# Two fp16 parts for the gate and first feed-forward products of a graph network's node update

## The chip, the cores and the metric

The kernel runs on one core of one Trainium2 chip. The metric is the device time of one execution in microseconds; the kernel before was timed three times. An execution is one launch of one program that holds all stages.

## The reference, cut to what matters

Two graph layers follow each other on 6250 nodes of 256 features and 206,250 edges. The change touches the first layer's dense part, which is this, for every node row:

```
h    = layernorm(x + attn_out @ O_w + O_b, ln1_w, ln1_b)
ffn  = relu(h @ f1_w + f1_b) @ f2_w + f2_b
h    = layernorm(h + ffn, ln2_w, ln2_b)
gi   = h @ gru_w_ih + gru_b_ih
gh   = h @ gru_w_hh + gru_b_hh
r, z = sigmoid(gi_r + gh_r), sigmoid(gi_z + gh_z)
n    = tanh(gi_n + r * gh_n)
out  = (1 - z) * n + z * h
x    = layernorm(x + out)
```

`attn_out` is the sum over a node's edges of `x1[dst] * x1[src]`; as all edges of a sum share `dst`, it is `x1 * agg`, with `agg` the sum of `x1[src]` from the stage before. The second layer needs `x @ W` and two scalars of each row, the "table". Everything is float32.

## The kernel before

The program has four stages: attention over heads for each tile of 128 rows; counting the edges between tiles and summing `x1` over them (`count_and_sum`); the node update (`update_rows`); weighing and summing for the second layer (`weigh_and_sum`). The last three share one block: each engine runs its part of one stage and goes on to the next with no barrier between.

The node update works on 49 tiles in 7 groups of 7 (`GROUP`, `GROUPS`). A group's steps are these, with the engine that runs each:

- `mult` (VectorE, L886): message row = x1 x agg, into the tile `u_attn`; `attn` (TensorE, L670, then ScalarE, L760): turned, and copied out of PSUM.
- `O` (TensorE, L681), `var1` (VectorE, L867 to L873: add the residual, statistics, mean and variance, epsilon), `rstd1` (GpSimd, L835), `norm1` (VectorE, L878).
- `h1` (TensorE turns the row, L670; ScalarE applies the norm's weight and bias while it empties PSUM, in two halves of 128 features, L767, in `scaled`).
- `f1` (TensorE, L697, `half_matmul`): eight steps for a group: four blocks of 128 hidden features for each half of the group's rows (448 rows a half, `HALF`). A step has a product for each of two chunks of 128 features (`KC`). `relu` (ScalarE, L790).
- `f2` (TensorE, L681, four chunks), `var2`, `rstd2`, `norm2`, and `h2`, as for the first norm.
- `gate`: sixteen such half steps with the GRU weights; `sigmoid` for r and z (ScalarE, L804), `reset` (VectorE, L916 and L919), `tanh` (ScalarE, L811), `blend` (VectorE, L926 to L930), `gru` (TensorE turns the result back, L741; ScalarE copies).
- `var3`, `rstd3`, `norm3`, `xmid` (turned and copied), `table` (TensorE, L681; ScalarE, L825), and stores of both results.

Every engine runs a list of such steps that is written out by hand: `UPDATE_TENSOR`, `UPDATE_SCALAR`, `UPDATE_VECTOR` and `UPDATE_POOL` (L532 to L557). `"f1:0+1"` is step 0 of `f1` of the next group, `"table:2-1"` step 2 of the last one. A list is run once per group, so that three groups are in work at a time. An engine takes its steps strictly in that order; a step that waits holds everything behind it. PSUM has two buffers for turned tiles (`u_tp`), two for `O`, `f2` and `table` together (`u_mo`) and four for the half steps (`u_hf`); a step waits until its buffer's former content has been read. So an `O` step waits for the statistics step that reads the `f2` or `O` step two places before it. `reset` n waits for gates 4n to 4n+3, and the GRU turns 0 to 2 wait for `blend` 0 and 1.

`UpdateWeights` loads the weights. `load_first` is issued in the counting stage (`prefetch["weights"]`); `load_rest` and the second group's rows are issued by SP at the start of the update, in one queue. `fold` (VectorE, L191 to L208) adds the two GRU weight blocks and prepares the table's two extra columns, once, after `norm1` of the last row of group 0.

## Time and profile before

| what | us |
|---|---|
| median of 3 runs | 2316.29 (2315.82 to 2318.16) |
| the profiled execution, its time | 2318.76 |
| its span in the trace | 2316.8 |
| TensorE busy in the span | 2250.7 |
| VectorE / ScalarE / GpSimd busy | 1888.8 / 1115.9 / 721.3 |
| attention and edge lines, about | 0 to 330 |
| counting and summing | 330 to 986 |
| node update | 986 to 1487 |
| weighing and summing | 1487 to 2316.8 |
| one middle group of the node update | 68.37 |

Times inside the trace count from the span's start. "Busy" is the time in which an engine had an instruction under way; a matmul's end is modelled, so what TensorE does is better read from the starts of its rows. A float32 matmul of the program shows as two records. "Granted clock" is the share of full speed (2.4 GHz) that TensorE was given; it has two levels, 1.2 and 2.4 GHz, and a value between is a mean over the stretch.

### The profile page before, as it was taken

What the parts mean: (1) busy time and instruction counts of PE and PEld (TensorE: products, weight loads), DVE (VectorE), ACT (ScalarE), POOL (GpSimd) and SP (SyncE); (2) the same over time, 40 slices, a digit from 0 to 9 for tenths busy, and PEclk for the clock granted to TensorE, in tenths of its full rate; (3) what the DMA queues carried; (4) which work ended last, traced back from release to release, by engine and by line L of the source; (5) the groups of instructions that cost most, each with busy time, mean ns of one, the idle gap of its engine ahead of it and who ended that gap; (6) DMA issues with size and microseconds to landing.
All of it is one profiled execution on the core that took longest, in us unless ns stands there. A gap on an engine that the chain in (4) does not pass through costs nothing.

```text
span 2316.8 us, 46009 instructions
## 1 busy us (share of the span) xinstructions
PE 2250.7 (97%) x16123; PEld 1624.2 (70%) x16123; DVE 1888.8 (82%) x2839; ACT 1115.9 (48%) x2019; POOL 721.3 (31%) x740
## 2 busy tenths in 40 slices
PE   7999969999999999989999999799999999999998
PEld 5777745555555555556666666488888888888887
DVE  8999977777777777577777776699989897989896
...
GB/s 82 46 48 48 36 100 129 131 155 135 129 148 140 129 138 152 153 144 20 80 106 98 65 48 25 70 166 131 106 140 97 132 100 128 99 130 104 124 111 69
DMA packets 416719, 242.86 MB, mean 105 GB/s; under 512 B 333872, under 2 KB 408368, under 8 KB 410320
## 3 DMA queue, kind: packets, MB, share of 16 engines
...
## 4 chain that ended last, share of the span: by engine, by line
PE 83%; DVE 1%; DMA 1%; SPq 0%; issue 0%; ACT 0%; POOL 0%; POOLq 0%; ACTq 0%
PE b_pagg L1574 22%; PE d_acc L2062 11%; PE d_acc L2064 11%; PE d_acc L2063 11%; PE u_hf L697 11%; PE u_mo L681 7%; PE b_pcounts L1585 6%; PE u_tp L670 2%; PE u_tp L741 0%; PE d_acc L2050 0%; DMA u_agg<-agg 0%; DMA e_pair<-in_pairs,e_idx_now 0%; SPq L629 0%; DVE d_weights L1852 0%; DVE d_weights_low L1860 0%
## 5 line engine op out<-in xcount | busy, mean ns | idle before, releaser
L2062 PE MATMUL d_acc<-d_rows_high,d_weights_high 128*128 128x258 f16 x2401 | 658.4, 274 | 9.2 <-DVE d_weights_low L1860 6.3
L2064 PE MATMUL d_acc<-d_rows_high,d_weights_low 128*128 128x258 f16 x2401 | 657.6, 274 | 0.0
L2063 PE MATMUL d_acc<-d_rows_low,d_weights_high 128*128 128x258 f16 x2401 | 657.4, 274 | 0.0
L1574 PE MATMUL b_pagg<-x_parts,b_counts 128*128 128x512 f16 x2401 | 581.5, 379 | 0.0
L1613 ACT CAST b_counts<-b_pcounts 128x784 f16<-128x784 f32 x392 | 318.3, 812 | 296.4 <-PE b_pcounts L1585 293.3
L1946 ACT CAST d_weights_high<-d_weights 128x1792 f16<-128x1792 f32 (+1 forms) x175 | 289.1, 1655 | 314.1 <-DVE d_weights L1852 166.9
L1852 DVE SCALAR_TENSOR_TENSOR d_weights<-d_s_exp,d_t_cap,d_counts 128x896 f32<-128x896 f16 (+1 forms) x343 | 405.3, 1222 | 1.3 <-ACT d_s_exp L1909 1.3
L1860 DVE TENSOR_TENSOR d_weights_low<-d_weights,d_weights_high 128x1792 f16<-128x1792 f32 (+1 forms) x175 | 358.6, 2050 | 53.1 <-ACT d_weights_high L1946 53.1
L1160 DVE TENSOR_TENSOR b_lo_hot<-b_nodes,b_ends 128x1024 bf16<-128x1024 f16 x392 | 273.6, 698 | 115.3 <-PE b_pcounts L1585 112.5
L1574 PEld LDWEIGHTS b_pagg<-x_parts,b_counts 128*128 128x128 f16 x2401 | 213.8, 97 | 194.0 <-issue 1.1
L2062 PEld LDWEIGHTS d_acc<-d_rows_high,d_weights_high 128*128 128x128 f16 x2401 | 235.3, 98 | 40.3 <-issue 10.1
L1585 PEld LDWEIGHTS b_pcounts<-b_key_hot,b_lo_hot 128*128 128x128 bf16 x3136 | 184.7, 99 | 103.5 <-DVE b_key_hot L1160 12.8
L2063 PEld LDWEIGHTS d_acc<-d_rows_low,d_weights_high 128*128 128x128 f16 x2401 | 235.8, 98 | 30.1
L2064 PEld LDWEIGHTS d_acc<-d_rows_high,d_weights_low 128*128 128x128 f16 x2401 | 235.2, 98 | 30.9
L1160 DVE TENSOR_TENSOR b_key_hot<-b_keys,b_ends 128x784 bf16<-128x784 f16 x392 | 221.3, 565 | 0.0
L1585 PE MATMUL b_pcounts<-b_key_hot,b_lo_hot 128*128 128x98 bf16 x3136 | 208.7, 209 | 11.0 <-DVE b_key_hot L1160 11.0
L2031 POOL TENSOR_TENSOR d_y<-d_y,d_xmid 128x256 f32<-128x256 f32 x42 | 74.7, 1812 | 421.7 <-ACT d_y L1956 421.7
L1485 POOL COPY b_ends<-edge_ends 128x128 f16<-128x128 f16 x98 | 41.0, 443 | 527.1 <-DMA edge_ends<-edges_found 416.6
L426 POOL TENSOR_TENSOR av_products<-scores,v 128x2048 f32<-128x2048 f32 x49 | 183.7, 3748 | 8.1 <-POOL scores L417 2.3
L835 POOL TENSOR_TENSOR u_rstd<-u_var_eps,minus_half 128x1 f32<-128x1 f32 x147 | 88.8, 613 | 293.1 <-DVE u_var_eps L873 293.0
L697 PE MATMUL u_hf<-u_h2T,gru 128*128 128x448 f32 x448 | 180.0, 539 | 0.0
L351 PE MATMUL p_x<-av_products,ident 128*128 128x256 f32 x588 | 140.8, 390 | 9.4 <-POOL av_products L428 9.0
...
## 6 DMA issues: line engine op xcount, KB each, us to landing
...
qx<-in_x SPq DMA_DIRECT2D x49, 128.0 KB, 2.0
x_table<-x_tile ACTq DMA_DIRECT2D x49, 128.0 KB, 1.7
agg<-b_sums SPq DMA_DIRECT2D x49, 128.0 KB, 4.3
...
```

The costliest lines, as they stand in the source:

```text
L426: nc.gpsimd.tensor_tensor(av[:, q % 2], p_b, v_b, ALU.mult).then_inc(weighted, 1)
L697: last = nc.tensor.matmul(hf[:, use % 4, 0:HALF], w[:, k, col:col + P], src[:, k, half * HALF:(half + 1) * HALF], start=(k == 0), stop=(k ...
L1160: return nc.vector.tensor_tensor(pairs, numbers.rearrange("p (c b) -> p c b", b=2).unsqueeze(1).broadcast_to(shape), paired(values, shape[ ...
L1574: last = nc.tensor.matmul(pagg[:, o, :], c16[:, o, hi, :], x1_parts[:, hi].rearrange("p m d -> p (m d)"), start=(hi == 0), stop=(hi == TIL ...
L1585: ins = nc.tensor.matmul(pcnt[:, b % 2, j, 0:KEYS], lo1[:, b % 2, j, :], key1[:, b % 2, j, :], start=True, stop=True)
L1613: nc.scalar.copy(c16[:, k, :, rows].rearrange("p t (j w) -> p t j w", w=WINDOW), counted).then_inc(kept, 1)
L1852: nc.vector.scalar_tensor_tensor(out=weights_of(wgt, t), in0=s_exp[:, bass.ds(J * cols, cols)], scalar=t_cap[:, t:t + 1], in1=cnt[:, t % G ...
L1860: nc.vector.tensor_tensor(unit_of(wl, u), unit_of(wgt, u), unit_of(wh, u), ALU.subtract).then_inc(split, 1)
L1946: nc.scalar.copy(unit_of(wh, u), unit_of(wgt, u)).then_inc(rounded, 1)
L2062: nc.tensor.matmul(acc[:, r, 0:HT], a, high[:, t, :], start=(t == 0), stop=False)
L2063: nc.tensor.matmul(acc[:, r, 0:HT], a, low[:, t, :], start=False, stop=False)
L2064: return nc.tensor.matmul(acc[:, r, 0:HT], b, high[:, t, :], start=False, stop=(t == TILES - 1))
```

## The change

`f1` and `gate` products no longer run on float32 operands. Weights and turned rows are each split into a high fp16 part and a low one, the rounding error of the first, also in fp16; a step sums high x high, low x high and high x low over both chunks, six fp16 matmuls in place of two float32 ones.

So that fp16 holds them, both operands are scaled. A bound for each feature of the turned rows follows from the norm's weight and bias (`bound_turned`); the norm's weight and bias are divided by it and the weights' rows multiplied (`weigh_f1`, `weigh_gru`). The weights are then scaled by their largest value. That is a maximum over partitions: each partition's maximum is stored to a line in memory and the line is loaded to all partitions (`pass_span`, SP), once for `f1` and once for the gates; `scale_of` (VectorE) makes the factor, `make_high` (ScalarE) and `make_low` (VectorE) the parts. The factor is undone in `relu`, `sigmoid` and `tanh`, by the scale of their activation.

For the rows, `scaled` casts each tile to fp16 behind its two scaled halves (ScalarE), and a new VectorE step `low1`/`low2`, one for rows 0 to 511 of the group and one for the other 384, subtracts. `f1` and `gate` steps wait for the low step of their half. The steps are put into the VectorE list, and in the TensorE list `gate:0` goes behind `table:2-1` and `O:0+1`; the ScalarE and GpSimd lists stay.

Messages are multiplied into the tile of `agg`, and the tile `u_attn` goes; the next group's `agg` is then loaded when the last message has been turned. Some small tiles move in memory.

```diff
+    def pass_span(self, nc, sp, i):
+        sp.wait_ge(self.weighed, (self.F1_WEIGHED, self.F1_WEIGHED + 4 + 2 * KC)[i])
+            sp.dma_start(self.spans[i].unsqueeze(1), self.largest[:, i:i + 1]).then_inc(self.span_out[i], 16)
+        sp.wait_ge(self.span_out[i], 16)
+        sp.dma_start((self.f1_span, self.gru_span)[i], self.spans[i].partition_broadcast(P)).then_inc(self.span_in[i], 16)
+
+    def scale_of(self, nc, dve, i):
+        dve.wait_ge(self.span_in[i], 16)
+        back, there = self.scale[:, i, 0:1], self.scale[:, i, 1:2]
+        nc.vector.tensor_reduce(back, (self.f1_span, self.gru_span)[i], AX.X, ALU.max).then_inc(self.scaled[i], 1)
...
+        nc.vector.tensor_scalar(back, back, LEAST, 1.0 / PART_LIMIT, ALU.max, ALU.mult).then_inc(self.scaled[i], 1)
...
+        nc.vector.reciprocal(there, back).then_inc(self.scaled[i], 1)
...
+    def make_high(self, nc, act, i):
+        act.wait_ge(self.scaled[i], 3)
+        for src, to in self.pieces(i):
+            nc.scalar.activation((self.f1_parts, self.gru_parts)[i][:, 0, :, to], src, ACT.Copy,
+                                 scale=self.scale[:, i, 1:2]).then_inc(self.high[i], 1)
+
+    def make_low(self, nc, dve, i):
+        for n, (src, to) in enumerate(self.pieces(i)):
+            dve.wait_ge(self.high[i], n + 1)
+            parts = (self.f1_parts, self.gru_parts)[i]
+            nc.vector.scalar_tensor_tensor(out=parts[:, 1, :, to], in0=src, scalar=self.scale[:, i, 1:2], in1=parts[:, 0, :, to],
+                                           op0=ALU.mult, op1=ALU.subtract).then_inc(self.low[i], 1)
+
     def fold(self, nc, dve):
...
+        self.weigh_gru(nc, dve)
...
 UPDATE_TENSOR = order(
...
-    "f2:6 gate:0 table:2-1 gate:1 O:0+1 O:1+1 gate:2 attn:3+1 O:2+1 gate:3 xmid:4-1 attn:4+1 table:3-1 O:3+1 attn:5+1 "
+    "f2:6 table:2-1 O:0+1 gate:0 gate:1 O:1+1 gate:2 attn:3+1 O:2+1 gate:3 xmid:4-1 attn:4+1 table:3-1 O:3+1 attn:5+1 "
...
 UPDATE_VECTOR = order(
-    "mult:0+1 norm1:6 var3:0-1 blend:2-1 mult:1+1 var3:1-1 var3:2-1 reset:3-1 norm3:0-1 norm3:1-1 blend:3-1 norm3:2-1 "
+    "mult:0+1 norm1:6 var3:0-1 low1:1 blend:2-1 mult:1+1 var3:1-1 var3:2-1 reset:3-1 norm3:0-1 norm3:1-1 blend:3-1 norm3:2-1 "
...
-    "norm2:2 norm2:3 var2:4 mult:3+1 var2:5 mult:4+1 var2:6 norm2:4 mult:5+1 mult:6+1 var1:0+1 var1:1+1 norm2:5 "
...
+    "norm2:2 norm2:3 var2:4 mult:3+1 low2:0 var2:5 mult:4+1 var2:6 norm2:4 mult:5+1 mult:6+1 var1:0+1 var1:1+1 norm2:5 "
+    "norm3:5-1 var1:2+1 norm2:6 reset:0 low2:1 var1:3+1 norm1:0+1 norm1:1+1 norm1:2+1 norm1:3+1 norm3:6-1 blend:0 var1:4+1 "
+    "reset:1 low1:0+1 var1:5+1 blend:1 norm1:4+1 var1:6+1 norm1:5+1 reset:2")
...
+            sp.wait_ge(turned["attn"], upto(0, GROUP - 1))
             load(agt[:], agg, 1, message_in)
+            weights.pass_span(nc, sp, 1)
...
-            def half_matmul(g, what, n, w, col, src, half, summed):
+            def half_matmul(g, what, n, parts, col, turned_parts, half, summed):
...
+                at = slice(half * HALF, (half + 1) * HALF)
+                products = [(k, i, j) for i, j in ((0, 0), (1, 0), (0, 1)) for k in range(KC)]
+                for k, i, j in products:
+                    last = nc.tensor.matmul(hf[:, use % 4, 0:HALF], parts[:, i, k, col:col + P], turned_parts[:, j, k, at],
+                                            start=((k, i, j) == products[0]), stop=((k, i, j) == products[-1]))
...
                 elif what == "f1":
                     half, m = n // FC, n % FC
-                    pe.wait_ge(evacuated["h1"], upto(g, 3 if half == 0 else GROUP - 1))
+                    pe.wait_ge(parts_low[0], 2 * g + half + 1)
...
-            def scaled(g, what, n, dst, norm):
+            def scaled(g, what, n, dst, parts, norm):
...
+                act.wait_ge(evacuated[what], upto(g, n))
+                nc.scalar.copy(parts[:, 0, :, n * P:(n + 1) * P], dst[:, :, n * P:(n + 1) * P]).then_inc(parts_high[norm], 1)
...
+            def low_parts(g, norm, half, src, parts):
+                at = slice(*PIECES[half])
+                dve.wait_ge(parts_high[norm], upto(g, 3 if half == 0 else GROUP - 1))
...
+                nc.vector.tensor_tensor(parts[:, 1, :, at], src[:, :, at], parts[:, 0, :, at], ALU.subtract).then_inc(parts_low[norm], 1)
+
+            weights.scale_of(nc, dve, 0)
             rows_done = 0
             for g, what, n in in_order(UPDATE_VECTOR):
                 if what == "mult":
                     dve.wait_ge(message_in, 32 * g + 32)
-                    if g:
-                        dve.wait_ge(turned["attn"], upto(g - 1, n))
-                    nc.vector.tensor_tensor(at[:, n, :], x1t[:, n, :], agt[:, n, :], ALU.mult).then_inc(attn_ready, 1)
+                    nc.vector.tensor_tensor(agt[:, n, :], x1t[:, n, :], agt[:, n, :], ALU.mult).then_inc(attn_ready, 1)
...
                 elif what == "norm1":
                     normalise(g, 0, n, h1[:, n, :], h1[:, n, :], h1_ready)
+                    if (g, n) == (0, 1):
+                        weights.make_low(nc, dve, 0)
...
                 elif what == "norm2":
                     normalise(g, 1, n, h2[:, n, :], h2[:, n, :], h2_ready)
+                    if (g, n) == (0, 1):
+                        weights.scale_of(nc, dve, 1)
+                        weights.scale_hidden_bias(nc, dve)
+                        weights.make_low(nc, dve, 1)
...
                 prefetch["rows"](sp)
+                prefetch["first_span"](sp)
...
                     if not build:
+                        prefetch["first_weights"](dve)
                         add_halves(k, s - 1)
                         add_halves(1 - k, s)
```

`prefetch["first_weights"]` is `bound_turned` and `weigh_f1`, `prefetch["first_span"]` is `pass_span` for `f1`; both stand in the counting stage.

Where the steps stand now, first on VectorE in a middle group, around the last row of `h1`. Before: a message (L886), `norm1:6` (L878), `var3:0` (L867 to L873), `blend:2` (L926 to L930):

```order
L886 TENSOR_TENSOR u_attn<-u_x1,u_agg 128x256
L878 TENSOR_SCALAR u_h1<-u_h1,u_mean_var0,u_rstd0 128x256
L867 TENSOR_TENSOR u_gru_rows<-u_gru_rows,u_nodes1 128x256
L869 BN_STATS u_stats<-u_gru_rows 128x6
L871 BN_AGGR u_mean_var2<-u_stats 128x2
L873 TENSOR_SCALAR u_var_eps2<-u_mean_var2 128x1
L926 TENSOR_TENSOR u_rT<-u_h2T,u_nT 128x448
```

and now the same place (line numbers are those of the changed kernel):

```order
L1020 TENSOR_TENSOR u_agg<-u_x1,u_agg 128x256
L1003 TENSOR_SCALAR u_h1<-u_h1,u_mean_var0,u_rstd0 128x256
L992 TENSOR_TENSOR u_gru_rows<-u_gru_rows,u_nodes1 128x256
L994 BN_STATS u_stats<-u_gru_rows 128x6
L996 BN_AGGR u_mean_var2<-u_stats 128x2
L998 TENSOR_SCALAR u_var_eps2<-u_mean_var2 128x1
L1013 TENSOR_TENSOR u_h1T_parts<-u_h1T,u_h1T_parts 128x2x384
L1070 SCALAR_TENSOR_TENSOR u_rT<-u_h2T,turned_bound,u_nT 128x448
```

The low step of the second half stands between `var3:0` and `blend:2`. On VectorE around the first half, in the same group, `reset:1` (L1060, L1063), then `low1:0`, `var1:5` and `blend:1` (from L1070) stand now as

```order
L1060 SCALAR_TENSOR_TENSOR u_nT<-u_hf,bhh,u_rT 128x448
L1063 TENSOR_TENSOR u_nT<-u_nT,u_hf 128x448
L1013 TENSOR_TENSOR u_h1T_parts<-u_h1T,u_h1T_parts 128x2x512
L992 TENSOR_TENSOR u_h1<-u_mo,u_x_plus_bias 128x256
L994 BN_STATS u_stats<-u_h1 128x6
L996 BN_AGGR u_mean_var0<-u_stats 128x2
L998 TENSOR_SCALAR u_var_eps0<-u_mean_var0 128x1
L1070 SCALAR_TENSOR_TENSOR u_rT<-u_h2T,turned_bound,u_nT 128x448
```

where before `var1:5` followed `reset:1` directly.

## Rows read from the trace of the kernel before

**Rows 1.** The page's chain by line; busy time in a middle group (span, engines, clock).
```profile
PE b_pagg L1574 22%; PE d_acc L2062 11%; PE d_acc L2064 11%; PE d_acc L2063 11%; PE u_hf L697 11%; PE u_mo L681 7%; PE b_pcounts L1585 6%; PE u_tp L670 2%; PE u_tp L741 0%; PE d_acc L2050 0%; DMA u_agg<-agg 0%; DMA e_pair<-in_pairs,e_idx_now 0%; SPq L629 0%; DVE d_weights L1852 0%; DVE d_weights_low L1860 0%
...
1184.03:1252.40 68.37, 68.37 (x279) 45.88 (x279) 49.14 (x133) 31.28 (x77) 27.73 (x42) 1.00 0.45 119
```
**Rows 2.** The chain in order of time: start, length, instruction and count.
```profile
973.51 12.10 PE b_pagg L1574 x56
...
1184.03 6.02 PE u_hf L697 x16
```
**Rows 3.** Timeline: start, length, instruction; a cast, two scaled tiles, a subtraction.
```profile
1490.54 0.41 ACT L1927 CAST d_rows_high<-d_y 128x258 f16<-128x258 f32 x1
...
1207.63 1.50 ACT L767 ACTIVATE u_h1T<-u_tp,norms 128x128 f32<-128x128 f32 x4 [2.39 <-PE u_tp L670]
...
1493.87 1.08 DVE L1860 TENSOR_TENSOR d_weights_low<-d_weights,d_weights_high 128x896 f16<-128x896 f32 x1
```
**Rows 4.** Timeline of TensorE in a middle group.
```profile
1192.69 0.38 PE L741 MATMUL u_tp<-ident,u_nT 128*128 128x128 f32 x2
...
1207.15 0.60 PE L670 MATMUL u_tp<-ident,u_h 128*128 128x128 f32 x4
1207.59 3.37 PE L697 MATMUL u_hf<-u_h1T,f 128*128 128x448 f32 x8
1210.79 0.38 PE L670 MATMUL u_tp<-ident,u_xmid 128*128 128x128 f32 x2
...
1246.46 1.03 PE L681 MATMUL u_mo<-wo,u_attnT 128*128 128x256 f32 x4
1247.33 0.38 PE L670 MATMUL u_tp<-ident,u_h 128*128 128x128 f32 x2
```
**Rows 5.** Timeline of VectorE in the same group; brackets: idle before, releaser.
```profile
1188.04 0.63 DVE L926 TENSOR_TENSOR u_rT<-u_h2T,u_nT 128x448 f32<-128x448 f32 x1
...
1189.36 0.62 DVE L930 TENSOR_TENSOR u_nT<-u_rT,u_nT 128x448 f32<-128x448 f32 x1
...
1197.47 0.62 DVE L926 TENSOR_TENSOR u_rT<-u_h2T,u_nT 128x448 f32<-128x448 f32 x1 [1.37 <-ACT u_nT L811]
...
1207.35 0.68 DVE L916 SCALAR_TENSOR_TENSOR u_nT<-u_hf,bhh,u_rT 128x448 f32<-128x448 f32 x1 [0.79 <-PE u_hf L697]
...
1208.61 0.73 DVE L878 TENSOR_SCALAR u_xmid<-u_gru_rows,u_mean_var,u_rstd 128x256 f32<-128x256 f32 x2
...
1244.50 0.42 DVE L867 TENSOR_TENSOR u_h<-u_mo,u_x_plus_bias 128x256 f32<-128x256 f32 x1 [0.82 <-PE u_mo L681]
...
1245.71 1.79 DVE L878 TENSOR_SCALAR u_h<-u_h,u_mean_var,u_rstd 128x256 f32<-128x256 f32 x4
```
**Rows 6.** TensorE after its wait in group 0, and the stretch after it by windows.
```profile
1009.30 0.45 PE L670 MATMUL u_tp<-ident,u_h 128*128 128x128 f32 x2 [3.77 <-DVE u_h L878]
...
1009.30:1014.30 5.00, 5.00 (x11) 2.53 (x12) 4.76 (x12) 1.44 (x3) 0.00 (x0) 0.66 0.00 0
```
**Rows 7.** Timeline of the start of the update; and a load's time to landing.
```profile
986.05 0.42 DVE L1515 SCALAR_TENSOR_TENSOR b_sums<-b_pagg,b_sums 128x256 f32<-128x256 f32 x1 [10.15 <-ACT b_sums L1617]
...
986.80 3.96 DVE L886 TENSOR_TENSOR u_attn<-u_x,u_agg 128x256 f32<-128x256 f32 x7 [0.20 <-DVE l_rank L1559]
...
988.77 3.26 POOL L845 TENSOR_TENSOR u_x_plus_bias<-u_nodes,rows 128x256 f32<-128x256 f32 x4 [1.36 <-DMA u_nodes<-in_x]
...
1008.49 0.43 DVE L886 TENSOR_TENSOR u_attn<-u_x,u_agg 128x256 f32<-128x256 f32 x1 [6.08 <-DMA u_agg<-agg]
...
1009.16 0.42 DVE L191 COPY gru<-u_nT 128x512 f32<-128x512 f32 x1
...
1015.15 0.42 DVE L208 TENSOR_REDUCE w<-u_zT 128x1 f32<-128x256 f32 x1
...
1022.46 1.89 PE L681 MATMUL u_mo<-f,u_hiddenT 128*128 128x256 f32 x8
...
qx<-in_x SPq DMA_DIRECT2D x49, 128.0 KB, 2.0
```

More of the change, by code:

```diff
@@ L159, in __init__, with until_table, until_gates @@
         self.squares, self.squared = sb("w1_squares", [P, D]), kit.sem("w1_squared")
-        self.FIRST, self.FFN, self.REST, self.FOLDED = 16 * 9, 16 * 2, 16 * 7, 3 + 4 * KC
-    def until_gates(self, whh, a, junk):
-        self.whh, self.a, self.junk = whh, a, junk
+        self.bounded, self.weighed = kit.sem("turned_bounded"), kit.sem("weights_weighed")
+        self.span_out = [kit.sem(f"span{i}_out") for i in range(2)]
+        self.span_in = [kit.sem(f"span{i}_in") for i in range(2)]
+        self.scaled, self.high = ([kit.sem(f"weights{i}_{s}") for i in range(2)] for s in ("scaled", "high"))
+        self.low = [kit.sem(f"weights{i}_low") for i in range(2)]
+        self.FIRST, self.FFN, self.REST, self.FOLDED = 16 * 9, 16 * 2, 16 * 7, 1 + 4 * KC
+        self.BOUNDED, self.F1_WEIGHED, self.WEIGHED = 6, KC + 1, KC + 1 + 2 + 2 * KC + 3
+    def until_table(self, f1, f1_span):
+        self.f1, self.f1_span = f1, f1_span
+    def until_gates(self, wih, whh, a, junk, gru_span):
+        self.wih, self.whh, self.a, self.junk, self.gru_span = wih, whh, a, junk, gru_span
     def load_first(self, nc, sp):
@@ L602, in update_rows @@
         ht_ready = kit.sem("table_row_ready")
+        parts_high, parts_low = ([kit.sem(f"u_h{i + 1}_{s}") for i in range(2)] for s in ("high", "low"))
+        PIECES = ((0, 4 * P), (4 * P, GROUP * P))
         attn_ready, xb_ready = kit.sem("attn_ready"), kit.sem("x_plus_bias_ready")
@@ L646, in sync @@
                     load(x1t[:], x1, g + 3, message_in)
+                    sp.wait_ge(turned["attn"], upto(g + 2, GROUP - 1))
                     load(agt[:], agg, g + 3, message_in)
@@ L695, in half_matmul @@
                         pe.wait_ge(new_pre, GQ * old_g + old_n // 4 + 1)
-                for k in range(KC):
-                    last = nc.tensor.matmul(hf[:, use % 4, 0:HALF], w[:, k, col:col + P],
-                                            src[:, k, half * HALF:(half + 1) * HALF],
-                                            start=(k == 0), stop=(k == KC - 1))
+                at = slice(half * HALF, (half + 1) * HALF)
[3 more added lines that the diff above has]
+                                            start=((k, i, j) == products[0]), stop=((k, i, j) == products[-1]))
                 last.then_inc(summed, 1)
@@ L704, in tensor @@
                     pe.wait_ge(attn_ready, upto(g, n))
-                    turn(g, what, n, at)
+                    turn(g, what, n, agt)
                 elif what == "O":
@@ L730, in tensor @@
                     half, m = q // KC, q % KC
-                    pe.wait_ge(evacuated["h2"], upto(g, 3 if half == 0 else GROUP - 1))
+                    pe.wait_ge(parts_low[1], 2 * g + half + 1)
                     if (g, n) == (0, 0):
+                        pe.wait_ge(weights.low[1], 2)
                         pe.wait_ge(weights.folded, weights.FOLDED)
-                    half_matmul(g, what, n, weights.gru, slot * D + m * P, h2T, half, gates_summed)
+                    half_matmul(g, what, n, weights.gru_parts, slot * D + m * P, h2p, half, gates_summed)
                 elif what == "gru":
@@ L780, in scalar @@
                     elif n == 0:
-                        act.wait_ge(weights.first_in, weights.FIRST)
-                    scaled(g, what, n, h1T, 0)
+                        act.wait_ge(weights.bounded, weights.BOUNDED)
+                        weights.make_high(nc, act, 0)
+                    scaled(g, what, n, h1T, h1p, 0)
                 elif what == "relu":
@@ L794, in scalar @@
                         act.wait_ge(o_ready, halved(g - 1, n))
-                    scaled(g, what, n, h2T, 1)
+                    elif n == 0:
+                        weights.make_high(nc, act, 1)
+                    scaled(g, what, n, h2T, h2p, 1)
                 elif what == "sigmoid":
@@ L896, in vector @@
                     normalise(g, 0, n, h1[:, n, :], h1[:, n, :], h1_ready)
+                    if (g, n) == (0, 1):
+                        weights.make_low(nc, dve, 0)
                     if (g, n) == (0, GROUP - 1):
                         weights.fold(nc, dve)
+                elif what == "low1":
+                    low_parts(g, 0, n, h1T, h1p)
+                elif what == "low2":
+                    low_parts(g, 1, n, h2T, h2p)
                 elif what == "var2":
@@ L2134, in build @@
                 held.close()
-                updating = update_rows(nc, k, c, w, a["x"], x1, agg, xmid, table, over, st_kept, flagged, norm_sems, prefetch)
+                updating = update_rows(nc, k, c, w, a["x"], x1, agg, xmid, table, over, st_kept, flagged, norm_sems, prefetch,
+                                       spans)
                 weighing = weigh_and_sum(nc, k, c, a["src"], a["dst"], table, counts, sums, xmid, out, st_kept, flagged, norm_sems,
```

128 lines of the change are left out of this document (100 added, 28 removed), and 2 rows, old and new, of the table UPDATE_VECTOR.

## The prediction

> **What bounds the kernel now.** I read the chain of waits first: TensorE holds most of it, and `u_hf`, the products that the change rewrites, has 11% [rows 1]. Then the table by stage: in a middle group of the node update TensorE is busy 68.37 of 68.37 us, VectorE 49.14, ScalarE 31.28 [rows 1]. So a group costs what TensorE's steps add up to, and VectorE has 19.2 us of slack per group, ScalarE 37. The timelines of one group show where that slack lies: each engine goes through its own hand-written list in order, and VectorE waits inside it [rows 5]. Shorter products pay only if the new VectorE and ScalarE steps stay inside that slack, at the places where they stand.
>
> **The products.** Now 16 records take 6.02 us [rows 2], four records a step: 1.505 us. A fp16 product of 512 columns costs 12.10/56 = 0.216 us [rows 2]; for 448 columns 0.189, six of them 1.134. A step saves 0.371 us; 24 steps a group save 8.9 us, 7 groups 62.3. TensorE alone would need 68.4 - 8.9 = 59.5 us per group.
>
> **Added work.** ScalarE rounds each turned tile to fp16: the nearest row is the cast of 258 columns, 0.41 us [rows 3]; 14 a group are 5.7 us, ScalarE 37. VectorE subtracts the high part: 896 columns take 1.08 us [rows 3], so 1024 take 1.21 and 768 take 0.95; 2 x (1.21 + 0.95) = 4.3 us, VectorE 53.6. By sums both fit in 59.5. But VectorE may not run past a step that waits, and each low step waits for the last ScalarE cast of its half. Two turned tiles are scaled in 1.50 us [rows 3]; with the casts I take 1.16 us for the first and 1.26 for the second. From the start of their turns (ScalarE starts 0.48 later, 1207.15 to 1207.63 [rows 3, 4]) the high parts of two tiles are there after 2.9 us. Other steps of VectorE: statistics of a row 1.2 (1244.50 to 1245.71 [rows 5]), reset 1.3 (1207.35 to 1208.61), blend 1.9 (1188.04 to the end of the row at 1189.36, 1189.98), normalise or message 0.4. A buffer is free when its reader's first row, 0.4, is done. TensorE: two turns 0.44 (1207.15 to 1207.59), an O or table step 0.87 (1246.46 to 1247.33 [rows 4]), an f2 step, with twice the chunks, 1.73.
>
> **Four new waits per group**, from the order lists:
> - *h1, second half.* `low1:1` stands ahead of blend 2. Today VectorE runs blend 2 at 1197.47, but h1 tiles 5 and 6 are turned only at 1207.15 [rows 4, 5]. It will stand idle until gate 15 has ended, plus 2.9, then 0.95: f1 step 4 starts 3.9 us after gate 15, TensorE was ready after two turns and a step, 1.6: wait 2.3. Behind it stand blend 2, a message, two statistics, reset 3, normalise: 1.9 + 0.4 + 2.4 + 1.3 + 0.4 = 6.4, so xmid 0 can be turned at 10.3. TensorE is ready at 5.1: wait 5.2. Then f2 step 0 waits 0.6 more, as its relu stands behind tanh 3. Sum 8.1 us. Today norm3 0 is there at 1208.61 and TensorE comes for it at 1210.79, without waiting.
> - *h1, first half.* `low1:0` stands between reset 1 and blend 1, and gate 10 and h1 turns 2 and 3 follow reset 1. From reset 1's end: gate 10 1.1, turns and high parts 2.9, low 1.2, statistics 1.2, blend 1.9: the first GRU turn at 8.3. TensorE has gate 10, two turns, an O step and gate 11, 3.6 us: wait 4.7. Today blend 1 ends at 1189.98, the turn is at 1192.69 [rows 4, 5].
> - *h2, second half.* `low2:1` stands ahead of the statistics that free the buffer for O step 5. From h2 turn 6 (1247.33 today): a copy of a message tile, scaling and cast end at 2.6, the low part at 3.6, the first add at 4.0; TensorE has 1.6 us of work: wait 2.4. The VectorE list is now late: h1 turn 0 waits 0.4, gate 10 waits 1.1 for reset 1. Sum 3.9.
> - *h2, first half.* gate 0 is moved behind a table and an O step, but both need buffers that f2 statistics 5 and 6 free, and `low2:0` stands ahead of them. From h2 turn 2: low part done at 4.1, table possible at 4.5, O at 6.1; TensorE is ready at 2.2 and 5.4: waits 2.3 and 0.7. Sum 3.0.
>
> Together 19.7 us, so a group takes 59.5 + 19.7 = 79.2 instead of 68.4: **+10.8**, six intervals from group 0 to group 6: **+65**. VectorE's own slack (68.4 less 49.1) was as large as these waits; but it lay before steps that now come behind the waits.
>
> **The clock.** TensorE idled 3.77 us for the last h1 tile of group 0 and was then granted 0.66 in the mean over the next 5.00 us: it fell from 2.4 to 1.2 GHz, which cost 1.7 us [rows 6]. The waits of 5.2 and 4.7 us are longer. I take one loss of 1.7 per group, since what follows the 5.2 us wait stands partly behind relu and blend anyway: **+10**. The Trainium skill (TensorE: Matmul & The Clock Gate, Part 1) says that the throttled state is the default and activity releases it; by that both waits would cost, and the sum would be 10 us higher.
>
> **The start.** VectorE's first step is now `scale_of`, which needs two small transfers behind each other. The first is queued behind the node rows, which POOL has at 988.77 [rows 7]. So it is back at about 989, and with 0.4 us of issue the second is there 2.4 us later (a 128 KB load lands in 2.0; no row shows a tiny transfer: bounds 0.5 us, and 6, VectorE's wait for the `u_agg` of group 1 at 1008.49). Three small operations behind it take 0.5: the first message moves from 986.80 to about 992.1, +5.3; the wait at 1008.49 absorbs some of it. Splitting f1 (1024 columns: ScalarE 1.0, VectorE 1.2), four casts and `low1:0` put f1 step 0 3.5 us further back. Then the fold, 6.4 us today (1009.16 to 1015.57 [rows 7]), grows by 4.7: at the rate per column of the subtraction, two scalings of 768 columns and two of 256 are 2.7, maxima over 1536 and 512 are 2.4, and a copy of 0.4 goes. It was hidden behind f1 and f2; now `low1:1` stands behind it and f1 step 4 waits. f2 step 2 comes at 1034.9 instead of 1022.46 [rows 7]; with 2.4 more for splitting the gate weights while VectorE waits for ScalarE: **+14.8** (bounds +8 and +22). Scaling f1 in the counting stage costs nothing: VectorE idles 10.15 us there [rows 7]; uncovered it would cost 4.
>
> **The end.** The last group's gates save 16 x 0.371 = 5.9; `low2:0` and `low2:1` take back 3.6: **-2.3**. The next `agg` load now waits for the seventh turn, not the message; some 20 us of the group then still lie ahead of its first use, and the whole wait for one is 6 us in rows 7, so nothing; were it late, its lateness would stand before every group. Multiplying in place changes no duration.
>
> **Sum.** The profiled execution took 2318.76: + 14.8 + 65 + 10 - 2.3 = 2406.3. It stood 2.5 above the median of the runs, 2316.29; so **2404 us**.
>
> **Rivals.**
> - *The waits stay off TensorE's path* (other side: faster). It would hold if VectorE reached `low1:1` and `low1:0` no earlier than their casts, so that reset 3 followed gate 15 as today. For it: VectorE is idle 19 us a group. Against: the lists above. It decides at reset 3: later than 2.2 us after today's place, and TensorE waits. Time: 2318.8 + 14.8 - 6 x 8.9 - 5.9 - 2.5 = 2272. Chance 0.12.
> - *Half of the waits overlap*: a late VectorE in one place finds the next cast done. A group then takes 69 to 70 us: 2318.8 + 14.8 - 2.3 - 2.5 + 6 x (0.6 to 1.6) = 2332 to 2338. Chance 0.13.
> - *The clock falls at both waits*, both being longer than the 3.77 us of rows 6: 2404 + 10 = 2414. Chance 0.20.
> - *The change doesn't do what it says*: fp16 parts are loaded six times where four were, and no step gets shorter. Then 62 us more, 2466. Against: the fp16 rows. Chance 0.03.
>
> **Numbers.** The forecast has 0.52. A measurement tells about 0.2% (4.6 us) from no change. Slower by more: forecast, clock, no gain and most of the half case, 0.85; within: 0.03; faster: 0.12. The forecast's own range is 2360 to 2430 (waits a quarter shorter and no loss of clock, to 1.5 us of VectorE crowding per group more). The range takes in the half case and leaves the fast one out: 2332 to 2432.
>
> **What would show it.** Right: a period of 79 to 82 us between f2 steps of two middle groups; `u_hf` steps of 1.13 us; VectorE idle by some 9 us before the 768-column `u_h1T_parts` and 4 before the 1024-column one; TensorE idle before the GRU and xmid turns with VectorE named. Wrong: a period under 68.4, TensorE busy throughout; or the low steps with no idle time ahead of them.

## The result and the profile after

| | before | after |
|---|---|---|
| median, us | 2316.15 | 2449.49 (4 runs, 2448.06 to 2452.38) |
| ratio, 95% interval | | 1.0573 (1.0560 to 1.0586) |
| span of the profiled execution | 2316.8 | 2447.1 |

The kernel is slower by 133 us where 88 were predicted. Where they lie, in the two profiled executions (the marks are VectorE's last sum of the counting stage, the first row of f2 step 2 in groups 0 and 6, and the row at which the chain of waits reaches the weights, `d_weights`, of the last stage):

| stretch | before | after | more | predicted |
|---|---|---|---|---|
| to the end of counting | 986.05 | 983.30 | -2.75 | 0 |
| to f2 step 2 of group 0 | 36.41 | 56.93 | +20.5 | +12.4 |
| to f2 step 2 of group 6 | 404.68 | 510.33 | +105.65 | +77.4 |
| to the weights | 67.81 | 68.13 | +0.3 | -2.3 |
| to the end | 821.85 | 828.4 | +6.6 | 0 |

The sum is 130.3, predicted 87.5. The first line was not followed up; in the profiles of the eight experiments that leave the counting stage as changed (m1 to m4, m6, m11, m12, m14) the mark lies between 982.9 and 985.6.

One middle group by windows (span, busy time of TensorE, weight load, VectorE, ScalarE and GpSimd, granted clock, DMA), two neighbours and five groups together; the second answers to the last row of [rows 1]:

```profile
1181.96:1265.44 83.48, 65.07 (x328) 44.24 (x326) 53.41 (x136) 38.30 (x91) 27.87 (x42) 0.92 0.17 56
1265.44:1352.56 87.12, 68.78 (x327) 46.49 (x326) 53.61 (x136) 38.45 (x91) 27.92 (x42) 0.88 0.34 93
...
1097.33:1523.22 425.89, 334.62 (x1632) 226.46 (x1630) 267.12 (x679) 190.90 (x453) 139.49 (x210) 0.90 0.18 56
```

A group takes 85.2 us (425.89 / 5) instead of 68.37. TensorE is busy 66.9 us of it and idle 18.3, where before it never idled; VectorE and ScalarE carry what was foreseen (53.4 and 38.2, predicted 53.6 and 37). The clock is 0.90 in the mean. The timeline of TensorE in the second of the two groups, the rows with a wait (in brackets) and some that follow them; compare [rows 4]:

```profile
1273.73 1.31 PE L815 MATMUL u_hf<-u_h1T_parts,f_parts 128*128 128x448 f16 x6 [2.18 <-DVE u_h1T_parts L1013]
1279.99 0.69 PE L786 MATMUL u_tp<-ident,u_xmid 128*128 128x128 f32 x2 [4.95 <-DVE u_xmid L1003]
1281.08 3.78 PE L797 MATMUL u_mo<-f,u_hiddenT 128*128 128x256 f32 x8 [0.40 <-ACT u_hiddenT L911]
...
1306.66 1.61 PE L797 MATMUL u_mo<-w,u_xmidT 128*128 128x258 f32 x4 [2.28 <-DVE u_h L992]
...
1325.75 1.10 PE L797 MATMUL u_mo<-wo,u_attnT 128*128 128x256 f32 x4 [2.25 <-DVE u_h L992]
...
1333.45 1.29 PE L815 MATMUL u_hf<-u_h2T_parts,gru_parts 128*128 128x448 f16 x6 [1.41 <-DVE u_nT L1063]
...
1342.06 0.69 PE L859 MATMUL u_tp<-ident,u_nT 128*128 128x128 f32 x2 [4.87 <-DVE u_nT L1075]
1342.54 1.93 PE L797 MATMUL u_mo<-w,u_xmidT 128*128 128x258 f32 x4
1344.26 0.63 PE L786 MATMUL u_tp<-ident,u_xmid 128*128 128x128 f32 x2
1344.68 2.45 PE L815 MATMUL u_hf<-u_h1T_parts,f_parts 128*128 128x448 f16 x6
```

Read the brackets first: seven waits, 18.3 us. Then the lengths behind the long ones: an f2 step takes 3.78 instead of 1.89, a table step 1.93 instead of 1.04, six fp16 products 2.45 instead of 1.30. That is half speed. VectorE in the same group has 23.6 of its 29 us of waits ahead of the low steps (`u_h1T_parts`, `u_h2T_parts`), where in [rows 5] they were spread over the list:

```profile
1272.71 0.96 DVE L1013 TENSOR_TENSOR u_h1T_parts<-u_h1T,u_h1T_parts 128x768 f16<-128x768 f32 x1 [11.30 <-ACT u_h1T_parts L890]
...
1304.95 1.23 DVE L1013 TENSOR_TENSOR u_h2T_parts<-u_h2T,u_h2T_parts 128x1024 f16<-128x1024 f32 x1 [2.33 <-ACT u_h2T_parts L890]
...
1324.31 0.96 DVE L1013 TENSOR_TENSOR u_h2T_parts<-u_h2T,u_h2T_parts 128x768 f16<-128x768 f32 x1 [5.61 <-ACT u_h2T_parts L890]
...
1337.64 1.23 DVE L1013 TENSOR_TENSOR u_h1T_parts<-u_h1T,u_h1T_parts 128x1024 f16<-128x1024 f32 x1 [4.33 <-ACT u_h1T_parts L890]
```

The stretches behind two of TensorE's waits by windows (columns as above, the seventh the clock), to be laid beside the 0.66 over 5.00 us of [rows 6]:

```profile
1281.08:1287.80 6.72, 6.72 (x20) 5.52 (x21) 5.04 (x13) 0.95 (x3) 1.74 (x4) 0.59 0.79 137
...
1342.06:1348.86 6.80, 6.80 (x23) 4.17 (x24) 4.65 (x14) 2.44 (x6) 1.20 (x2) 0.56 0.01 2
```

And the start, which answers to [rows 7]: SP stores the largest values (128 words) behind the node rows, loads them back, VectorE waits for that, and f1 step 4 of group 0 waits for the low step behind the fold.

```profile
977.22 2.71 SPq L252 DMA_DIRECT2D weights_span<-weights_largest  x1
...
990.60 0.34 SPq L254 DMA_DIRECT2D u_table<-weights_span  x1
...
995.18 0.29 DVE L260 TENSOR_REDUCE weights_scale<-u_table 128x1 f32<-128x128 f32 x1 [11.33 <-DMA u_table<-weights_span]
...
995.88 2.44 DVE L1020 TENSOR_TENSOR u_agg<-u_x,u_agg 128x256 f32<-128x256 f32 x7
...
1030.05 2.42 PE L815 MATMUL u_hf<-u_h1T_parts,f_parts 128*128 128x448 f16 x6 [9.71 <-DVE u_h1T_parts L1013]
```

### The profile page after: what moved, and what is told of

The parts are those of the page before. It is cut to its first block, busy times and chain, and to the rows that moved or that the text cites. A ratio compares the mean times of both kernels' runs of the same rounds, so it can differ in the third digit from the quotient of the medians.

```text
span 2447.1 us, 46826 instructions
## 1 busy us (share of the span) xinstructions
PE 2241.6 (92%) x16459; PEld 1619.5 (66%) x16459; DVE 1932.4 (79%) x2893; ACT 1169.0 (48%) x2120; POOL 721.9 (30%) x740
## 4 chain that ended last, share of the span: by engine, by line
PE 73%; DVE 6%; ACT 4%; issue 3%; DMA 1%; SPq 0%; POOL 0%; POOLq 0%; DVEq 0%; ACTq 0%
PE b_pagg L1723 21%; PE d_acc L2211 11%; PE d_acc L2213 11%; PE d_acc L2212 11%; PE u_mo L797 7%; PE b_pcounts L1734 6%; PE u_hf L815 5%; PE u_tp L786 1%; ACT u_h2T L885 1%; ACT u_h1T L885 1%; PE u_tp L859 1%; DVE u_stats L994 1%; DVE u_rT L1070 1%; DVE u_rT L1073 1%; DMA weights_span<-weights_largest 1%
## 5 line engine op out<-in xcount | busy, mean ns | idle before, releaser
L815 PE MATMUL u_hf<-u_h2T_parts,gru_parts 128*128 128x448 f16 x672 | 145.2, 364 | 8.7 <-DVE u_nT L1063 8.2
```

What stands on the lines that cost most here:

```text
L815: last = nc.tensor.matmul(hf[:, use % 4, 0:HALF], parts[:, i, k, col:col + P], turned_parts[:, j, k, at], start=((k, i, j) == products[0]) ...
```

## The experiments

Medians against the kernel before, run beside them on the same chip:

| run | us | ratio (95%) | one group, us |
|---|---|---|---|
| m1_h1_second | 2408.14 | 1.0394 (1.0377 to 1.0411) | 77.6 to 78.9 |
| m2_h1_first | 2409.15 | 1.0395 (1.0378 to 1.0412) | 78 to 79 |
| m3_all_four | 2326.18 | 1.0044 (1.0030 to 1.0059) | 64.7 |
| m4_filler | 2424.22 | 1.0464 (1.0446 to 1.0481) | 82.0 |
| m5_span_first | 2328.41 | 1.0051 (1.0037 to 1.0064) | |
| m6_gate0_back | 2346.44 | 1.0127 (1.0111 to 1.0142) | 68.1 |
| m7_start | 2320.83 | 1.0017 (1.0008 to 1.0026) | |
| m8_tensor_order | 2313.86 | 0.9987 (0.9978 to 0.9996) | 63.8 |
| m9_span_own_queue | 2312.01 | 0.9977 (0.9967 to 0.9987) | |
| m10_longer_stream | 2307.81 | 0.9957 (0.9943 to 0.9971) | 63.8 |
| m11_four_products | 2365.38 | 1.0212 (1.0197 to 1.0228) | 71.8 |
| m12_filler_two | 2417.17 | 1.0434 (1.0418 to 1.0450) | 80.7 |
| m13_span_early | 2303.54 | 0.9941 (0.9928 to 0.9955) | |
| m14_changed_longer | 2444.35 | 1.0552 (1.0536 to 1.0569) | |
| m15_both | 2301.04 | 0.9932 (0.9918 to 0.9946) | |

**The low steps' places (m1 to m3).** Theory W: the low steps cost by where they stand in VectorE's list. Rival L: the added work costs, wherever it stands. Only words of `UPDATE_VECTOR` move; m1 has the first pair, m2 the second, m3 all four.

```diff
-var3:0-1 low1:1 blend:2-1 mult:1+1 var3:1-1 var3:2-1 reset:3-1 norm3:0-1 norm3:1-1
+var3:0-1 blend:2-1 mult:1+1 var3:1-1 var3:2-1 reset:3-1 norm3:0-1 low1:1 norm3:1-1
-reset:1 low1:0+1 var1:5+1 blend:1 norm1:4+1
+reset:1 var1:5+1 blend:1 low1:0+1 norm1:4+1
-mult:3+1 low2:0 var2:5 mult:4+1 var2:6 norm2:4
+mult:3+1 var2:5 var2:6 low2:0 mult:4+1 norm2:4
-reset:0 low2:1 var1:3+1 norm1:0+1 norm1:1+1 norm1:2+1 norm1:3+1 norm3:6-1 blend:0
+reset:0 var1:3+1 norm1:0+1 norm1:1+1 norm1:2+1 norm1:3+1 norm3:6-1 low2:1 blend:0
```

> low1:1 alone stands behind reset 3 and norm3 0 instead of ahead of blend 2 (one word of the VectorE list). Theory W (VectorE's list holds blend, reset and normalise behind a low step that waits for ScalarE; TensorE then waits, and runs at the lower clock for a while): the wait of 4.6 us ahead of the turn of xmid 0 and the 0.4 us of relu go, with the 3.1 us that the rows behind them lose at the lower clock; the 2.2 us ahead of f1 step 4 stay. 7 to 8 us a group, seven groups: 2449 - 52 = 2397 us (2390 to 2410). W without the clock: 5.0 x 7 = 35, 2414. Rival L (the added work itself sets the period: more ScalarE and VectorE work per group, slower relu and sigmoid): the work is the same, so 2449.

> low1:0 alone stands behind var1 5 and blend 1 instead of ahead of them. Theory W: the wait of 4.86 us ahead of GRU turn 0 goes, and the 3.0 us lost at the lower clock behind it: 7.9 x 7 = 55, 2394 us (2388 to 2408). W without the clock: 34, 2415. Rival L: 2449.

> All four low steps later in the VectorE list: low1:1 behind norm3 0, low1:0 behind blend 1, low2:0 behind the f2 statistics 6, low2:1 behind norm1 3 and norm3 6. Theory W: of 18.3 us of waits a group some 5 stay (f1 step 4 2.2, gate 10 1.4, gate 0 about 1), and of 7.2 us of clock loss 1 to 2: a group takes 59.5 + 5 + 1 to 2 = 65 to 67 us instead of 85.2, so 2449 less 7 x 18 to 20 = 2309 to 2323 us. Rival L: the same work, 2449. Rival R (all that is left is crowding: TensorE waits elsewhere for a VectorE that is late at other steps): between, 2340 to 2400.

m1 takes 41 us away, m2 40 (less than the 52 and 55 expected), all four 123; m3's 2326 lies 3 us above its range, though its middle group is as short as forecast: the interval from group 0 to group 1 shrank less (84.4 to 68.0 us). L is refuted: the same work is done. A middle group of m3 by windows, four rows of its TensorE, and two low steps of its VectorE, which now find their casts nearly done:

```profile
1204.81:1269.53 64.72, 60.16 (x327) 42.18 (x327) 53.06 (x137) 38.04 (x92) 29.07 (x43) 1.00 0.46 125
```

```profile
1208.38 0.38 PE L859 MATMUL u_tp<-ident,u_nT 128*128 128x128 f32 x2
...
1225.25 1.31 PE L815 MATMUL u_hf<-u_h1T_parts,f_parts 128*128 128x448 f16 x6 [2.20 <-DVE u_h1T_parts L1013]
1226.40 0.38 PE L786 MATMUL u_tp<-ident,u_xmid 128*128 128x128 f32 x2
1226.62 1.89 PE L797 MATMUL u_mo<-f,u_hiddenT 128*128 128x256 f32 x8
```

```profile
1209.00 1.22 DVE L1013 TENSOR_TENSOR u_h1T_parts<-u_h1T,u_h1T_parts 128x1024 f16<-128x1024 f32 x1 [1.20 <-ACT u_h1T_parts L890]
...
1224.22 0.97 DVE L1013 TENSOR_TENSOR u_h1T_parts<-u_h1T,u_h1T_parts 128x768 f16<-128x768 f32 x1 [0.42 <-ACT u_h1T_parts L890]
```

The turn of xmid 0 and the GRU turn wait no longer; 4.6 us of waits are left, the clock is 1.00, and TensorE's work at full speed can be read: 60.2 us. With it the 85.2 us of the changed kernel split into 60.2 of work, 18.3 of waits and 66.9 - 60.2 = 6.7 of clock.

**The clock as a cost of its own (m4, m12).** All waits stay; TensorE gets work that nobody reads ahead of the waiting steps.

```diff
+                if what == "fill":
...
+                    for _ in range(n):
+                        nc.tensor.matmul(tp[:, use % 2, D:2 * D], c["ident"][:], weights.wo[:, 0, :], start=True, stop=True)
-f1:3+1 f1:4+1 xmid:0
+f1:3+1 fill:4 f1:4+1 fill:9 xmid:0
-gate:11 gru:0
+gate:11 fill:9 gru:0
-f2:6 table:2-1
+f2:6 fill:4 table:2-1
-gate:5 O:5+1
+gate:5 fill:4 O:5+1
```

> Nothing is moved; ahead of four waiting steps of TensorE (f1 4, xmid 0, GRU turn 0, table 2, O 5) stand 4 or 9 float32 products of 256 columns that nobody reads (0.43 us each), into a PSUM buffer that the next turn writes. They cover 1.7 to 3.9 us of each wait. Theory W with the clock as a cost of its own: waits end where they ended, no rows at half speed behind them: 7.2 us a group less, 2449 - 50 = 2399 us (2392 to 2412). Rival: the slow rows behind the waits have another cause (their operands come late, PSUM): 2449 or, as far as the fillers overrun the waits, slower.

> As m4_filler, with 11 instead of 9 idle products ahead of xmid 0 and one more ahead of f2 0 (its wait of 0.65 us for relu). In m4_filler the clock stayed at 1.0 behind GRU turn 0, table 2 and O 5, but was 0.57 for the 3.95 us behind xmid 0, where 1.1 and 0.65 us of idle time were left. Theory C (idle time itself makes the clock fall): with both gaps filled f2 0 runs at the full clock and some 2 us a group go: 2424 - 14 = 2410 us (2405 to 2414), period 80 instead of 82.0. Rival: the clock falls there for another reason (270 GB/s of loads run at that moment): 2424 to 2428.

m4 gained 25.3 us, of which 6.5 belong to the last stage (below): the group fell from 85.2 to 82.0, not by 7.2. Its windows, from the fillers ahead of xmid 0 on, show where the rest was:

```profile
1268.03:1274.24 6.21, 4.48 (x21) 3.43 (x19) 5.93 (x16) 1.43 (x3) 3.72 (x6) 1.00 1.09 297
1274.24:1278.19 3.95, 3.95 (x12) 3.19 (x13) 2.77 (x5) 0.21 (x1) 0.29 (x1) 0.57 0.94 163
```

There 1.08 and 0.65 us of idle time were left close together. m12 fills both (11 products instead of 9, one more ahead of f2 0), and the same f2 step runs at full speed, with the loads still under way (173 GB/s over the 3.95 us from the two products on):

```profile
1268.79 0.44 PE L786 MATMUL u_tp<-ident,u_xmid 128*128 128x128 f32 x2 [0.21 <-DVE u_xmid L1013]
1269.06 0.60 PE L829 MATMUL u_tp<-wo,ident 128*128 128x256 f32 x2
1269.87 1.99 PE L797 MATMUL u_mo<-f,u_hiddenT 128*128 128x256 f32 x8 [0.21 <-ACT u_hiddenT L921]
```

So idle time lowered the clock, not the loads, which moved 163 GB/s behind xmid 0 in m4. m12's median, 2417, missed the 2410 expected: 4.5 us of the 6.7 came back per group, and the waits are longer by what the slow rows had covered of them.

**The products and gate 0 (m11, m6).** m11 adds low x low to m3, m6 takes gate 0 of m3 back to its old place.

```diff
-                products = [(k, i, j) for i, j in ((0, 0), (1, 0), (0, 1)) for k in range(KC)]
+                products = [(k, i, j) for i, j in ((0, 0), (1, 0), (0, 1), (1, 1)) for k in range(KC)]
```

```diff
-table:2-1 O:0+1 gate:0 gate:1 O:1+1
+gate:0 table:2-1 gate:1 O:0+1 O:1+1
```

> As m3_all_four, with the product low x low added: eight fp16 matmuls a step instead of six. Theory P (where the low steps don't hold VectorE, TensorE's steps add up to the group's period): 24 steps x 2 x 0.189 = 9.07 us a group, seven groups: 2326 + 63 = 2389 us (2375 to 2392; less as far as the longer steps fill the 4.6 us of waits that are left). Rival: the period is held by VectorE or ScalarE, and the longer products hide: 2326 to 2345.

> As m3_all_four, but gate 0 stands ahead of table 2 and O 0 again, as in the kernel before. Theory W: gate 0 now waits some 3 us for low2:0 (TensorE is there at 1246.9, the low step ends at 1249.9), table and O stand behind it, and the 1.2 us ahead of gate 0 go: 1.9 us a group, 2326 + 13 = 2339 us (2335 to 2345), up to 2355 if the clock falls behind the wait. Rival: its place doesn't matter, 2326.

Of the 9.07 us more of products a group, TensorE's busy time shows 8.6, and the group is 7.05 longer: its waits fell from 4.6 to 3.0 us (those ahead of gate 10 are gone). The median, 2365, lies below the range, for that and because the stop of the last stage was short in this run (1.9 us, see below). Products count nearly in full once the waits are away. Gate 0 in its old place costs 20 us (2.9 us of wait ahead of it in a group, and 1.7 us more of busy time behind it, at a mean clock of 0.97 over the group): moving it was right for this order.

**The start (m5, m7, m9, m13, m15).**

```diff
-                prefetch["rows"](sp)
                 prefetch["first_span"](sp)
+                prefetch["rows"](sp)
```

> As m3_all_four, and SP passes the first span before it loads the first group's rows, not behind them. In the changed kernel the store of the largest values is issued at 977.22, behind 2.7 MB of rows, the load behind it only at 990.60, and VectorE begins at 995.18, 11.9 us after its last step of the counting stage. Theory S (that queue sets the start): the first message comes about 9 us earlier and all that follows with it, 2326 - 9 = 2317 us (2314 to 2320). Rival F (the f1 step 4 of group 0 waits for the fold, and the fold for its weights, whatever the first message does): 2323 to 2326.

> As m5_span_first, and the fold is split: the sum, scaling and largest values of the GRU weights stay behind norm1 6 of group 0, the two extra columns of the table (4.9 us) go behind low1:1. Theory S: f1 step 4 of group 0, which waited 10 us for low1:1 behind the fold, starts 4.9 us earlier: 2317 - 5 = 2312 us (2309 to 2316). Rival: VectorE is late at the f2 statistics then, and nothing is won: 2317.

m5 won nothing: its first message came only 1.2 us earlier than in m3 (10.5 against 11.7 us behind the last sum). So theory S fell, and rival F, which says nothing of a store that is late by itself, was not tested. Its timeline:

```profile
974.15 1.10 SPq L252 DMA_DIRECT2D weights_span<-weights_largest  x1
983.23 0.32 SPq L254 DMA_DIRECT2D u_table<-weights_span  x1
...
994.23 2.44 DVE L1020 TENSOR_TENSOR u_agg<-u_x,u_agg 128x256 f32<-128x256 f32 x7 [4.50 <-DMA u_agg<-agg]
```

The store takes 9 us with no node rows ahead of it; SP stands in its wait, and now the rows are late. In the changed kernel the second span, of the gates, travels while the DMA engines have nothing else; its rows in the list of issues (the last number is the time to landing):

```profile
u_zT<-weights_span SPq DMA_DIRECT2D x1, 64.0 KB, 4.7
weights_span<-weights_largest SPq DMA_DIRECT2D x1, 0.5 KB, 7.1
```

So the pair costs 11.8 us by itself. m7, which also takes the table's columns out of the fold and puts them behind `low1:1`, won 7.6 us against m5; 4.9 were expected, and the 2312 us forecast counted on m5's gain too.

```diff
+                    if not build:
+                        prefetch["first_span"](act)
                     if use:
                         act.wait_ge(summed, s)
```

> As m8_tensor_order, but the first span is stored and loaded by ScalarE's DMA queue, ahead of its last copy of the counting stage, where ScalarE idles 10 us; SP only loads rows. m5_span_first showed that the 0.5-KB store needs 9.1 us with nothing behind it in its queue, and 6.9 to 7.1 on idle DMA engines, the 64-KB load 4.7. Theory S2 (the two transfers are slow by themselves, and lie on the path only because SP's one queue puts them in a row with the node rows): from 972 on they end at 984 to 987, beside the rows, and the first message comes 8 to 11 us earlier: 2314 less 8 to 11 = 2303 to 2306 us. Rival Q (the DMA engines serve the rows first whatever the queue): the span is back at 990 as in the changed kernel, 2310 to 2314.

ScalarE's own queue (m9, over m8) won 2 us, not 8 to 11: beside the rows the store took 11.8 us, and ScalarE's last copy of the counting stage stood behind the wait for it. Two theories on the queue had fallen, so m13 took the transfers off the path: the scaling of f1 moves to the second step of counting, the store one step ahead of the load.

```diff
+                        if isinstance(s, int) and s == 1 and b in (4, 6):
+                            prefetch["first_weights"](dve, b == 6)
...
+                    if isinstance(s, int) and s == TILES - 1:
+                        prefetch["first_span_out"](sp)
+                    if not build:
+                        prefetch["first_span_in"](sp)
```

> As m10_longer_stream, but the scaling of f1 and its largest values are made in the second step of the counting stage, 600 us earlier, and SP stores the span one step before the stage's last (about 13 us ahead of the load) and loads it ahead of the node rows. Theory S2 (the two transfers, 7 to 12 and 5 to 6 us by themselves, are what stands ahead of the first message): the span is there before the counting stage ends, the first message follows that end within 1 to 2 us instead of 6 to 12, and ScalarE's last copy waits for nothing: 2308 less 7 to 10 = 2298 to 2301 us. Rival N (the node rows, which need 7 to 8 us and up to 15 beside other transfers, set the start): 2304 to 2308.

> As m13_span_early, with the 64 idle transposes split: 24 ahead of the first message, 40 ahead of f1 step 4 of group 0, where TensorE waits 5.6 us. In m13_span_early they ran from 984.33 to 991.5 at the lower clock (0.11 us each), past the first message at 986.16, and held the first turn by about 5 us. Theory S2 (the span transfers were the start's excess, and m13_span_early gave half of it to the idle transposes): 2303.5 less 3 to 5 = 2298.5 to 2300.5 us. Rival N (the start is held by the node rows and the first group's chain of norms): 2303 to 2304.

In m13 the first message comes at 986.16, but the idle transposes ran until 991.5 and held the first turn: 2303.5 instead of the 2298 to 2301 expected. m15 splits them (24 there, 40 ahead of f1 4). The start in the profiles, counted from VectorE's last sum of the counting stage:

| kernel | first message | f2 step 2 of group 0 |
|---|---|---|
| before | 0.75 | 36.4 |
| changed | 12.6 | 56.9 |
| m5_span_first | 10.5 | 56.5 |
| m7_start | 10.7 | 50.8 |
| m8_tensor_order | 10.9 | 50.9 |
| m15_both | 2.8 | 39.6 |

Of the start's 20.5 us the fold ahead of `low1:1` is thus 5.7 (m5 to m7), and 11.3 go from m8 to m15: 8.1 of them are the transfers, by the first message. The other 3.2 came behind it, where the mean granted clock of the stretch is 0.96 in m15, with its idle transposes, and 0.80 in m8; what each gave is not separated. The median of m15, 2301.0, is just above the range expected.

**The last stage (m10, m14).** TensorE stops once in the weighing stage, at the same place in every kernel, with no releaser that the profile shows. Its waits there, in the kernel before and in the changed one:

```profile
PE d_acc L2062 <- issue: 2.9, 1, 2.9
```

```profile
PE d_acc L2211 <- issue: 6.0, 1, 6.0
```

```diff
+            for _ in range(64):
+                nc.tensor.transpose(hf[:, 3, 0:P], c["ident"][:], c["ident"][:])
```

> As m9_span_own_queue, with 64 more transposes of the identity by TensorE at the start of the update, where it waits for the first message anyway; nobody reads them. In the weighing stage TensorE stops once, at the same place in every kernel: 2.9 us in the kernel before and 2.8 in m4_filler (whose TensorE has some 180 products more), 5.8 to 6.4 in the changed kernel and the others. Theory I (the stop is the arrival of instructions, and its length depends on where in the stream it falls): the stop changes its length with no edit near it; if it goes back to 2.8, 4 to 6 us less, 2298 to 2302. Rival: it belongs to the changed update stage, and stays at 6: as m9_span_own_queue within 2 us.

> The changed kernel itself, with 64 transposes of the identity by TensorE ahead of the update, as in m10_longer_stream, and nothing else. Theory I (the stop of TensorE in the weighing stage depends on the length of its instruction stream): the stop is 2 to 3 us instead of 6.0 and the rows behind it keep the full clock, 2449 - 6 = 2443 us (2440 to 2446), of which none comes from the update. Rival: the stop belongs to what the changed update leaves behind (memory, queues): 2449.

m10 came out at 2307.8, 4.2 us below m9, with a stop of 2.5 us, as theory I has it; the 2298 to 2302 us of the forecast, which it missed, had been counted from a faster m9. The stop is 5.8 to 6.4 us in the changed kernel and in m1, m2, m3 and m5 to m9, which have as many TensorE instructions, and 1.9 to 3.1 in m4 and m10 to m15, which have more. In m14, the changed kernel with 64 transposes more, the weights come at 1618.65 (1618.69 without them), so the update is the same, and the last stage takes 822.3 us instead of 828.4:

```profile
PE d_acc L2213 <- issue: 2.8, 1, 2.8
```

The stop itself is 3.2 us shorter there. The rest is the clock again: the 8 us behind the stop by windows, in the changed kernel and in m14 (the seventh number is the clock):

```profile
1980.43:1988.50 8.07, 8.07 (x47) 6.05 (x48) 6.09 (x5) 1.69 (x1) 0.00 (x0) 0.63 0.66 116
```

```profile
1977.17:1985.20 8.03, 8.03 (x73) 7.13 (x74) 8.00 (x9) 2.65 (x3) 0.00 (x0) 1.00 0.50 49
```

Behind the stop of 6.0 us the clock is 0.63 in the mean, which costs 3.0 us (8.07 x (1 - 0.63)); behind that of 2.8 us it is 1.00. That 64 instructions more ahead of the update take 6.1 of the 6.6 us away is shown; what TensorE waits for is not.

**TensorE's order (m8).** Over m7: a message turn and O 1 ahead of gate 0, h1 turns 2 and 3 ahead of gate 10, h1 turns 5 and 6 between gates 13, 14 and 15, relu 3 ahead of tanh 3, low1:1 ahead of reset 3.

```diff
-table:2-1 O:0+1 gate:0 gate:1 O:1+1 gate:2 attn:3+1 O:2+1
+table:2-1 O:0+1 attn:3+1 O:1+1 gate:0 gate:1 gate:2 O:2+1
...
-gate:13 gate:14 gate:15 h1:5+1 h1:6+1 f1:3+1
+gate:13 h1:5+1 gate:14 h1:6+1 gate:15 f1:3+1
```

> As m7_start, and TensorE's and ScalarE's lists follow the low steps: a message turn and O 1 ahead of gate 0, h1 turns 2 and 3 ahead of gate 10, h1 turns 5 and 6 between gates 13, 14 and 15, relu 3 ahead of tanh 3, low1:1 ahead of reset 3 again. Theory W: of 4.6 us of waits that stay in a group of m3_all_four (2.2 f1 4, 1.2 gate 0, 0.5 gate 10, 0.4 and 0.3 f1 0 and 1) some 2 to 2.7 go, period 62 to 62.7 instead of 64.7: 2312 less 14 to 19 = 2293 to 2298 us. Rival R: the waits come back elsewhere (gru 3, xmid 0, relu), 2305 to 2312.

7 us came, half of what was hoped: the group is 63.8 us, rival R for the other half, with new waits of 0.3 to 0.4 us ahead of GRU turns and xmid 0. It is the first that beats the kernel before, by 0.13%; with the start and the stop mended as well, m15_both is faster by 0.7% (0.9932).

## Why the prediction was too low

- **Product step: right.** Six fp16 products take 1.14 us (18 of them from 1266.41 to 1269.82; predicted 1.134); TensorE's work is 60.2 us a group, predicted 59.5.
- **Added work: right in size.** The cast takes 0.41, the low steps 1.23 and 0.96 us. Not foreseen: with the scale operand relu and sigmoid take 0.72 instead of 0.63 us, tanh 0.76 instead of 0.68. In m3 none of TensorE's waits is for them.
- **The four waits: right at seven of nine steps.** Measured in the group shown against predicted: f1 step 4 2.18 (2.3), xmid 0 4.95 (5.2), relu 0.40 (0.6), GRU turn 4.87 (4.7), O 5 2.25 (2.4), gate 10 1.41 (1.1), table 2.28 (2.3), h1 turn and O 0 nothing (0.4 and 0.7). In all 18.3 against 19.7, and m1, m2 and m3 remove them by the cause that was named.
- **The clock: the step that failed.** "I take one loss of 1.7 per group, since what follows the 5.2 us wait stands partly behind relu and blend anyway" stood for +10 us. Measured is 6.7 a group, 30 us more over six intervals; with it the sign named for the forecast, a period of 79 to 82 us, failed with 85.2. Two things were wrong in it: what follows the wait is TensorE's own work and was slowed (the f2 step behind relu took 3.78 us), and a loss is larger than the one of [rows 6] (6.80 x (1 - 0.56) = 3.0 us behind the GRU turn, 2.8 behind xmid 0). In the second of the two groups shown the clock also fell at the table step's wait of 2.28 us (0.57 over the 3.37 us from that step on), in the first it stayed at 1.00 there and came back sooner behind the long waits: the clock cost 4.9 us there and 8.6 here, hence 83.5 and 87.1. The rival that the clock falls at both waits had the right direction, and priced each at 1.7 as well. The rule cited from the Trainium skill (TensorE: Matmul & The Clock Gate, Part 1), that the throttled state is the default, agrees: in both groups the clock was low again behind the waits of 4.6 us and more.
- **The start: a term mis-sized.** The two transfers were priced at 2.4 us beyond the queue, bounds 0.5 and 6; they take 11.8 with idle DMA engines, and the first message came 11.8 us later instead of 5.3: the store was back 7.3 us behind the last sum, not 3.0, and the load was there 4.5 us later, not 2.4. The Trainium skill (SBUF — State Buffer, The DMA setup-cost knee) puts a roughly fixed 2 us on every transfer; the runs show 7 and 4.7 for these two, and the measurement decides.
- **The end** was +0.3 instead of -2.3: the last group's low steps cost as much as its gates saved; with their places changed, in m3, it is -1.5.
- **The weighing stage was taken as unchanged**: +6.6, the longer stop (3.1) and the lower clock behind it (3.0). Nothing in the profile of before told of it but the 2.9 us of the same stop. The Trainium skill (Runtime: NRT & Kernel Launch, Instruction fetch mechanics) describes the refill of instructions in blocks as mostly hidden; whether this stop is one, no run here shows.
- **The messages in place and the later agg load: right**, VectorE shows no wait for an `agg` load in the update.

The misses make up the 43 us between 87.5 and 130.3: over the six intervals the clock adds 30, TensorE's longer work 4, the interval from group 0 to group 1 (63.1 us before, 84.4 now, so it grew by more than the others) 2 beyond what was foreseen, and the shorter waits take back 8; the start adds 8, the end 3, the last stage 7, and the first line of the table takes 3 away.
